# The rounding step of a weight ternarization: ScalarE or GpSimd, inside attention tiles 8 to 15

## What was changed

The rounding moves from ScalarE to GpSimd, where it stands behind the multiplication of the probabilities (L976) of the same unit. In the first unit of a tile a small addition of one column into `carry_p` stands before it. The sign stays where it was in ScalarE's order and waits, as before, for `w_round`. The wait for 1/gamma_w (`bias_step`) moves to GpSimd too, whose loop over the tiles is split in two for it.

```diff
@@ ScalarE
-                def round_w(i, m):
-                    if m == 0:
-                        act.wait_ge(S["st_ld"], (i + 1) * 16 * NM)
-                    nc.scalar.activation(stage[:, m, :], stage[:, m, :], ACT.Identity, scale=rgam[:, m:m + 1],
-                                         bias=magic[:, 0:1]).then_inc(S["w_round"], 1)
...
-                        if u % W == 0 and g < NM and terns:
-                            round_w(i, g)
...
-                act.wait_ge(S["bias_step"], 1)
@@ GpSimd
+                def round_w(i, m):
+                    if m == 0:
+                        pool.wait_ge(S["st_ld"], (i + 1) * 16 * NM)
+                        nc.gpsimd.tensor_tensor(carry_p[:, :], mhalf[:, :], mhalf[:, :], ALU.add)
+                    nc.gpsimd.tensor_scalar(stage[:, m, :], stage[:, m, :], rgam[:, m:m + 1], MAGIC,
+                                            ALU.mult, ALU.add).then_inc(S["w_round"], 1)
+
-                def tile(i, last=False):
+                def tile(i, last=False, terns=False):
...
                         nc.gpsimd.tensor_tensor(p3, p3, rc[u % 2][:, :].unsqueeze(2).to_broadcast([P, HU, KW]),
                                                 ALU.mult).then_inc(S["p_ready"], 1)
+                        if u % W == 0 and g < NM and terns:
+                            round_w(i, g)
...
-                with pool.Fori(1, T - 1) as i:
+                with pool.Fori(1, WCH) as i:
                     tile(i)
-                tile(T - 1, last=True)
+                pool.wait_ge(S["bias_step"], 1)
+                with pool.Fori(WCH, T - 1) as i:
+                    tile(i, terns=True)
+                tile(T - 1, last=True, terns=True)
```

## The computation

```python
def bit_linear(x, w, b):
    gamma_x = clip(max(abs(x), axis=-1), 1e-5)
    x_dq = clip(round(x * 127 / gamma_x), -128, 127) * gamma_x / 127
    gamma_w = clip(mean(abs(w)), 1e-5)
    w_dq = clip(round(w / gamma_w), -1, 1) * gamma_w      # the ternarization
    return einsum('bsd,hd->bsh', x_dq, w_dq) + b

x = x + xattn(layernorm(x), ctx_2048, itok)               # 16 heads, 2048 query rows
n = layernorm(x)
x = x + bit_linear(silu(bit_linear(n, gate_w, gate_b)) * bit_linear(n, val_w, val_b), out_w, out_b)
```

## Where the time went without the edit

| what | before |
| --- | --- |
| device time, median of 3 runs (lowest to highest) | 864.62 us (864.58 to 866.11) |
| the profiled execution: its own time / its span | 866.52 us / 864.6 us |
| TensorE matmul busy over the span | 801.6 us (93%) |
| VectorE busy | 569.6 us (66%) |
| ScalarE busy | 531.4 us (61%) |
| GpSimd busy | 205.8 us (24%) |
| ScalarE rounding, L761 | 24 instructions, median 1248 ns, from 363.9 to 607.4 us |
| ScalarE sign, L768 | 24 instructions, median 1154 ns, from 368.9 to 610.6 us |
| mean granted clock of TensorE | 0.972 of full speed |

### Profiler output for the unedited kernel

The page is one execution under the profiler, slowest core; times in us unless marked ns, Lnnn a source line. Parts: engine busy times, 40 slices in busy tenths (PEclk is TensorE's granted clock), DMA queues, the critical chain, the costliest instruction groups (busy, mean ns, idle before and its releaser), DMA issues.

```text
span 864.6 us, 18377 instructions
## 1 busy us (share of the span) xinstructions
PE 801.6 (93%) x6273; PEld 535.7 (62%) x6298; DVE 569.6 (66%) x1508; ACT 531.4 (61%) x1239; POOL 205.8 (24%) x314
## 2 busy tenths in 40 slices
PE   4877699999999999899999999999869999999995
PEld 2444587787787787687787787787424454454542
DVE  6767656656656756566666666666546888878872
ACT  1567467667667667386686686686526556465562
POOL 2070213213213213123123123122201222222221
PEclk9968999999999999899999999999989999999999
DMA  9962020110220210111201101201000000000000
GB/s 338 374 187 87 7 75 12 74 73 8 78 73 7 78 73 7 72 30 57 73 27 58 73 24 61 73 27 54 16 3 13 13 24 24 12 24 12 24 25 25
DMA packets 21649, 51.74 MB, mean 60 GB/s; under 512 B 3952, under 2 KB 7152, under 8 KB 21488
## 3 DMA queue, kind: packets, MB, share of 16 engines
q1 hardware_dynamic: 18288, 40.84, 13.1%
q0 software_dynamic: 3328, 10.49, 3.8%
HBM read 47.08 MB, written 4.19 MB: 59 GB/s over the span
## 4 chain that ended last, share of the span: by engine, by line
PE 76%; DVE 10%; issue 4%; ACT 3%; POOL 3%; SPq 2%; DMA 1%; DVEq 0%; POOLq 0%; ACTq 0%
PE bank L506 15%; PE bank L575 12%; PE bank L595 6%; PE bank L477 6%; PE bank L476 6%; PE bank L447 5%; PE bank L495 4%; DVE tB L1240 3%; PE bank L578 3%; PE bank L484 3%; PE bank L456 2%; PE bank L382 2%; PE bank L471 2%; PE bank L586 2%; PE bank L421 2%
## 5 line engine op out<-in xcount | busy, mean ns | idle before, releaser
L506 PE MATMUL bank<-vo,win 128*128 128x512 f16 x768 | 177.3, 380 | 0.0
L958 POOL TENSOR_TENSOR qrt<-tA,tB 128x256 f32<-128x256 f32 x64 | 46.2, 722 | 413.3 <-DVE tB L1240 413.3
L575 PE MATMUL bank<-tern,stage 128*128 128x512 bf16 x489 | 130.2, 385 | 7.1 <-issue 5.2
L506 PEld LDWEIGHTS bank<-vo,win 128*128 128x128 f16 x768 | 75.1, 98 | 91.8 <-issue 1.8
L1259 DVE TENSOR_TENSOR psplit<-pr_all,psplit 128x384 f16<-128x384 f32 x64 | 35.7, 558 | 128.9 <-ACT psplit L755 128.9
L1240 DVE TENSOR_TENSOR tB<-bank,csT 32x256 f32<-32x256 f32 x256 | 107.6, 420 | 3.5
L477 PE MATMUL bank<-win,qrt 128*128 128x96 f32 x512 | 100.6, 279 | 0.0
L476 PE MATMUL bank<-win,ql 128*128 128x96 f32 x512 | 98.5, 275 | 0.0
L743 ACT COPY pt_sb<-bank 96x1024 f16<-96x1024 f16 x64 | 64.4, 1006 | 53.6 <-PE bank L484 53.6
L755 ACT CAST psplit<-pr_all 128x384 f16<-128x384 f32 x64 | 32.6, 509 | 95.2 <-POOL pr_all L976 95.2
L575 PEld LDWEIGHTS bank<-tern,stage 128*128 128x128 bf16 x512 | 49.3, 99 | 61.1 <-issue 8.9
(11 more groups left out here) (214 smaller groups left out, 1650.4 us busy)
## 6 DMA issues: line engine op xcount, KB each, us to landing
stage<-in_gate SPq DMA_DIRECT2D x16, 512.0 KB, 3.5
stage<-in_val SPq DMA_DIRECT2D x16, 512.0 KB, 4.3
stage<-in_outw SPq DMA_DIRECT2D x16, 512.0 KB, 5.2
vo<-in_ctxT SPq DMA_DIRECT2D x4, 1024.0 KB, 9.5
tern<-in_wo SPq DMA_DIRECT2D x1, 4096.0 KB, 22.3
stage<-in_uqT SPq DMA_DIRECT2D x1, 1536.0 KB, 13.1
x_all<-in_itok SPq DMA_DIRECT2D x1, 1024.0 KB, 4.4
win<-in_qr SPq DMA_DIRECT2D x1, 768.0 KB, 8.0
```

The costliest lines, as they stand in the source:

```text
L506: mm = nc.tensor.matmul(ps_out[:, :], ol[u % 2][:, q, j, :], vo[:, h, w, :], start=(h + w + q == 0), stop=(h == H - 1 and w == 1))
L575: nc.tensor.matmul(ps[c % 2][:, :], xqT[:, k, :], w[:, k, c * 512:(c + 1) * 512], start=(k == 0), stop=False)
```

## Measured

Change in run time: +0.51%.

| | device time, median (lowest to highest) | ratio to before, 95% interval |
| --- | --- | --- |
| before | 864.62 us (863.51 to 866.49, 5 runs) | |
| the change | 868.97 us (868.06 to 871.99, 5 runs) | 1.0051 [1.0031, 1.0072] |

The kernel became slower by 4.35 us. The profiled execution of after is the slowest of its five: 871.99 us, span 870.1 us, against 866.52 us and a span of 864.6 us for the one of before. So what follows rests on stretches inside the traces and not on the two spans.

The account below looks back on a forecast made before the run. The prediction took TensorE to bound the stretch where the change acts. It added 8 tiles x 0.7 = 5.6 us for the late copy and perhaps 0.5 us for the residual, and predicted 870.7 us, range 865.8 to 879.0.

Parts of the forecast that it names:

- TensorE bounds the part where the change acts: Four units of attention, 453 to 484 us: TensorE busy 30.74 of 31.00 us, so relieving ScalarE gives back almost nothing.
- The sign waits for GpSimd: First unit of a tile: sign and copy start 0.85 us late; after 0.16 us spare, TensorE stands about 0.7 us.
- The spacer: GpSimd, first unit of a tile, ahead of the rounding pass: expected to take 0.41 us.
- The pass: GpSimd's rounding of 1024 columns: bounded between about 0.9 and 2.5 us from other instructions, taken as 1.5 us.
- Perhaps 0.5 us more because the residual runs beside the pass: VectorE's residual of the probabilities now runs beside GpSimd's pass: perhaps 0.5 us more in the whole kernel.
- Units two and three cost nothing: Units two and three of a tile: no spacer, and other ScalarE work precedes the sign, so nothing was counted.
- The sum: Whole kernel: 8 tiles x 0.7 = 5.6 us, with perhaps 0.5 us more for the residual beside the pass.
- the term for the copy: First unit of eight tiles: TensorE waits for the late copy of the transposed probabilities, 8 x 0.7 = 5.6 us.

Follow-up runs that it names:

- second trace of the change: The changed kernel run once more with no edit, for a second trace and time: 868.95 us against 865.23 us for before, ratio 1.0050 [1.0031, 1.0069].

## Afterwards

### Why the forecast time held and its mechanism did not

The forecast was 870.7 us within 865.8 to 879.0 us, slower with a chance of 0.80; the kernel took 868.97 us, 4.35 us more than before. The main cause of the measured slowdown is not the one that the forecast summed up. It is that VectorE's subtraction for the low half of the first unit's probabilities is held up while GpSimd's rounding pass runs beside it: it takes 1.08 us instead of 0.56 us, TensorE needs it at once, and each of the eight tiles loses 0.47 us there.

A tile has four units, and a stretch below is the time from the start of one unit's scores on TensorE to the start of the next unit's. The low half is what is left when the high half, in float16, is subtracted from the probabilities.

**TensorE bounds the part where the change acts, so freeing ScalarE gives back almost nothing.** Right in kind, a little short in size. TensorE was busy 30.74 of 31.00 us before. Yet the stretch from the fourth unit's scores to the next tile's became shorter, from 7.80 to 7.53 us: ScalarE used to round the third unit's piece from 480.41 us on and could start the high half of that unit's probabilities only at 481.54 us, so VectorE's work behind it came late, and with it GpSimd's rotary addition, for which TensorE waited 0.19 us; that wait is gone. That gave back 7 x 0.27 = 1.9 us. With a GpSimd pass whose result nobody reads added to the kernel before, where ScalarE still rounds, the stretch stayed at 7.80 us.

**The sign waits for GpSimd, so the copy behind it is late and TensorE stands 0.7 us a tile.** This is the step that failed. Two of its terms were too large. The spacer, a one-column addition, took 0.20 us instead of 0.41 us: the 0.41 us came from additions that ran beside VectorE's subtraction (from 465.94 us for 0.43 us, the subtraction from 465.76 to 466.32 us) and were held up by it. The pass took 1.12 us instead of 1.5 us. So the sign, and the copy behind it, came 0.20 us late and not 0.85 us: the copy started 3.07 us behind the start of the unit's scores instead of 2.87 us. And TensorE didn't stand for the copy. Its transposes of the probabilities were themselves 0.44 us late; the matmul that reads the copy followed them at 2.16 us, as before at 2.12 us, and started 0.45 us after the copy's end. With the sign of the first piece put one unit later the kernel took 868.41 us, ratio 1.0043 [1.0025, 1.0062], and the first stretch (from the second unit's scores to the third's, with the transposes of the first unit in it) stayed at 8.19 us, against 7.72 us before the change. The copy ended 4.06 us behind the start of the scores, and before the change the matmul started 4.03 us behind it. So by this estimate the late sign alone, with the transposes on time, would cost a few hundredths of a microsecond a tile; no run had it alone.

**Perhaps 0.5 us more because the residual runs beside the pass.** The residual is VectorE's subtraction. The right mechanism, named in half a sentence and mis-sized: it is 8 x 0.47 = 3.8 us, not 0.5 us. The spare time at that place could be read before: the subtraction ended at 466.32 us and the transposes that need it started at 466.46 us. What a hold has beyond these 0.14 us comes out on TensorE. When GpSimd waited for the subtraction before it rounded the first piece (with the sign also later), the subtraction took 0.56 us again, the first stretch 7.72 us, and the kernel 865.39 us, ratio 1.0004 [0.9994, 1.0013]. When a GpSimd pass of 896 columns whose result nobody reads was added to the kernel before, the subtraction took 0.97 us, the first stretch 8.07 us, and that kernel 869.52 us, ratio 1.0043 [1.0025, 1.0061].

The Trainium skill, in "SBUF — State Buffer", section "SBUF: two separate sides", says that VectorE and GpSimd share a pair of ports as "an exclusive lock, not a bandwidth split", and that a VectorE operation with two SBUF inputs, as this subtraction is, blocks against a GpSimd operation that reads SBUF; whichever starts first keeps the pair for its whole instruction. The traces agree: the pass, which starts first, takes 1.12 us beside the subtraction and 1.11 us alone, and the subtraction is held for as long as what was left of the pass, less 0.15 us.

| | pass left when the subtraction starts | subtraction longer by |
| --- | --- | --- |
| first unit | 466.71 + 1.12 - 467.16 = 0.67 us | 1.08 - 0.56 = 0.52 us |
| second unit | 474.39 + 1.11 - 474.98 = 0.52 us | 0.93 - 0.56 = 0.37 us |
| third unit | 482.10 + 1.12 - 482.81 = 0.41 us | 0.82 - 0.56 = 0.26 us |
| the pass that nobody reads, first unit | 467.34 + 1.01 - 467.79 = 0.56 us | 0.97 - 0.56 = 0.41 us |

**Units two and three cost nothing.** Right in seven tiles: the subtraction is longer there too, but the second stretch (from the third unit's scores to the fourth's) kept its 9.34 us and the third became shorter. In the last tile, where TensorE has no next tile to prepare, the second stretch grew by 0.32 us.

**The sum.** 8 x 0.7 = 5.6 us was forecast for the copy and 0.5 us for the subtraction. What was found: 3.8 us for the first units' subtraction, 0.3 us for the last tile's second, less 1.9 us for the third units, which makes 2.2 us; and about 0.9 us at the hand-over to the feed-forward part, from the start of the last unit's scores to the first feed-forward result (54.2 us, second trace of the change, against 53.3 us; 56.1 us in its first trace), where TensorE's clock stood at its lower level, 1.2 GHz, for longer in every trace with rounding on GpSimd. That the clock is the cause there rests on its rows alone; no run changed it by itself. The kernel whose first rounding waits for the subtraction shows the same: its units from tile 8 on are 1.5 us shorter than before, its hand-over is 54.3 us, and as a whole it is no faster than before. Of 4.35 us these explain about 3.1 us, which lies inside the interval of the measurement, 2.7 to 6.2 us. The remaining 1.2 us were not located.

That the forecast time was near is luck: the term for the copy was too large by 5.6 us, the one for the subtraction too small by 3.6 us, and a gain of 1.9 us and a loss of about 0.9 us were missing.

### What to carry to other kernels

Before moving an elementwise pass to an idle GpSimd, list the VectorE instructions that will run beside it, those with two inputs in SBUF first, and take from the trace how long each result lies before its reader needs it; where that is less than the pass, put the pass behind that instruction with a wait. Here the wait brought the kernel back to its time before, not below it. Idle time on GpSimd is free only where VectorE isn't on its way to the engine that bounds the kernel. An engine that looks far from critical on average can still hold the critical one up in one unit of four, so look at each unit for both the gain and the loss.

### What the runs showed of the hardware

- The hold works the other way as well: GpSimd's one-column power behind the pass took 0.89 us, not 0.58 us, in the unit where the subtraction was still running (467.80 to 468.24 us), and 0.59 us when the pass came later. Its one-column addition took 0.43 us beside the subtraction and 0.19 to 0.20 us without it. So part of an instruction's duration in a trace can be time in which it was held up; it doesn't show as idle time.
- VectorE's normalization of 512 float32 columns, with one tensor input, took 0.77 us instead of 0.54 us where it started while GpSimd's gather ran (469.26 to 470.33 us). Before the change the gather had ended, at 467.59 us, when it started at 468.02 us. That the gather is the cause is not shown by a run of its own.
- A 128 x 4 VectorE operation on SBUF took 1.70 us beside GpSimd's memset of 2048 columns (611.88 us, 1.80 us long), and 0.17 us elsewhere; this was there before the change. In the timeline of before, VectorE and GpSimd:

```profile
612.01 1.70 DVE L1278 TENSOR_SCALAR nm<-mx 128x4 f32<-128x4 f32 x1
```

```profile
611.88 1.80 POOL L972 MEMSET projw<- 128x2048 f32 x1 [2.22 <-ACT tern L768]
```

- GpSimd did the rounding of 1024 float32 columns in 1.12 us, ScalarE in 1.25 us; the pass kept its 1.11 us when nothing ran beside it. The Trainium skill, in "GPSIMD Engine Reference", section "Engine selection", calls one-input work on GpSimd roughly line-rate; these numbers agree.
